# Output stage: relus in fours behind each chunk's root, the FFN one block sooner, the group norm of two groups on GpSimd, the last relus on VectorE

### What does this kernel compute?

```python
# x: (8, 2048, 1024), one batch element per core
mod = silu(c) @ wmod                      # sa, ca, ga, sb, cb, gb, each (8, 1, 1024)
h = layernorm(x) * (1 + ca) + sa
q, k, v = h @ W_q.T, h @ W_k.T, h @ W_v.T # 16 heads of 64
y = ((q k^T) * decay / 8) v               # per head, causal decay gamma**(t-s)
yn = groupnorm(y per head over all t) * gn_weight + gn_bias
x = x + ga * (yn @ W_o.T)                 # "x2"
h = layernorm(x) * (1 + cb) + sb
s = h @ Win + bin                         # (2048, 64)
r = relu(s[..., None] * W1 + b1)          # (2048, 64, 16)
g = sum(r * W2, -1) + b2
x = x + gb * (g @ Wout + bout)
```

### Which lines change?

In the loop of the output stage, ScalarE takes the root of chunk t first, then (odd t) ffn_g, then four of the eight relus of a pair (0 to 3 at odd t, 4 to 7 at even t), and then writes the normed chunk; before, all eight relus stood in front of the root at odd t. The FFN's matmuls move: ffn_in of pair p goes from behind out_proj 2p+4 to behind out_proj 2p+3, ffn_mid from 2p+6 to 2p+5, ffn_out of chunk t from out_proj t+7 to t+6, with the adds and the stores. The group norm's scale and shift of groups 2 and 3 goes from VectorE to GpSimd, ahead of its last four loads of x. In the tail, relu(5) goes into the loop, relu(6) is split around turned_2(15), and chunk 15's relus go to VectorE (eight multiply-adds from PSUM, one max). ps_s(15) and the second buffer ps_g1(14) change their places.

```diff
--- before.py
+++ after.py
@@ -81,7 +81,6 @@
 GN_AT = {POS["v", 4 * g, 0] + 9 + j: (g, j) for g in range(3) for j in range(8)}
 
 
-POOL_T = ()
 GN_LAST_AT = {93: (0, 4, 12, 14), 94: (4, 8, 12, 14)}
 FOLD_AT = {82 + j: j for j in range(8)}
 
@@ -204,7 +203,10 @@
 
 
     def ps_s(t):
-        return ps_b[:, 512:640] if t == 14 else psKV[:, 0:128]
+        return ps_b[:, 512:640] if t == 14 else ps_b[:, 0:128]
+
+    def ps_g1(t):
+        return psKV[0:64, 0:128] if t == 14 else psM[0:64, 0:128]
 
 
     def h2T(pr):
@@ -226,7 +228,7 @@
         + ["d_seq",
            "t_mod", "t_hT", "t_kT", "t_blk", "t_S", "t_Y", "t_P", "t_sbw", "t_gn",
            "t_A", "t_s", "t_g", "t_o", "t_h2",
-           "a_sil", "a_tab", "a_sd", "a_hn", "a_hT", "a_kT", "a_v", "a_y", "a_P", "a_gn", "a_r", "a_g", "a_h2", "p_hn"]
+           "a_sil", "a_tab", "a_sd", "a_hn", "a_hT", "a_kT", "a_v", "a_y", "a_P", "a_gn", "a_r", "a_g", "a_h2", "p_yn"]
     )
     S = {n: nc.alloc_semaphore(n) for n in sem_names}
     vm = {}
@@ -441,6 +443,16 @@
                 v.wait_ge(S["t_o"], t + 1)
                 done(v.tensor_add(xr(t), ps_o(t), xr(t)), ("out", t))
 
+            def relu_last():
+                v.wait_ge(S["t_s"], 9)
+                v.wait_ge(S["t_g"], 2)
+                hid8 = hid(7).rearrange("p (j t) -> p j t", j=8)[:, :, 128:256]
+                for j in range(8):
+                    done(v.tensor_scalar(hid8[:, j, :], ps_s(15), w1[:, j:j + 1],
+                                         b1f[:, j:j + 1], ALU.mult, ALU.add))
+                settle()
+                done(v.tensor_scalar_max(hid8, hid8, 0.0), "relu15")
+
             for t in range(NCH):
                 v.wait_ge(S[f"s_xr{t % 12}"], 16 * (t // 12 + 1))
                 v.wait_ge(S["t_A"], t + 1)
@@ -448,12 +460,13 @@
                 done(v.tensor_add(xr(t), ps[:], xr(t)), ("x2", t))
                 settle()
                 ln_stats(16 + t, xr(t))
-                if t >= 7:
-                    out_add(t - 7)
+                if 6 <= t < 15:
+                    out_add(t - 6)
                 ln_scale(16 + t)
-                if t in (1, 3):
-                    gn_apply(2 + t // 2)
-            for t in range(9, NCH):
+            for t in range(9, 12):
+                out_add(t)
+            relu_last()
+            for t in range(12, NCH):
                 out_add(t)
 
         @blk.scalar
@@ -582,28 +595,29 @@
                 sc.wait_ge(S["t_g"], 7 + t - 13)
                 if t == 14:
                     sc.wait_ge(S["t_o"], 12)
-                sc.activation(gT[1][0:64, 128 * (t - 14):128 * (t - 13)], psM[0:64, 0:128],
+                sc.activation(gT[1][0:64, 128 * (t - 14):128 * (t - 13)], ps_g1(t),
                               AF.Identity, bias=sm_sb[0:64, I_B2:I_B2 + 1],
                               scale=1.0).then_inc(S["a_g"], 1)
 
             for t in range(NCH - 1):
+                ln_sd(16 + t)
                 if t >= 5 and t % 2 == 1:
-                    relu((t - 5) // 2, 0, 8)
-                if t >= 6 and t % 2 == 0:
-                    ffn_g((t - 6) // 2)
-                ln_sd(16 + t)
-                if t not in POOL_T:
-                    ln2_apply(t)
-            relu(5, 0, 8)
+                    ffn_g((t - 5) // 2)
+                if t >= 3:
+                    if t % 2 == 1:
+                        relu((t - 3) // 2, 0, 4)
+                    else:
+                        relu((t - 4) // 2, 4, 8)
+                ln2_apply(t)
+            turned_2(14)
             ln_sd(31)
-            turned_2(14)
             ffn_g(5)
             ln2_apply(15)
-            relu(6, 0, 8)
+            relu(6, 0, 2)
             turned_2(15)
+            relu(6, 2, 8)
+            ffn_g(6)
             relu_1(14)
-            ffn_g(6)
-            relu_1(15)
             ffn_g1(14)
             ffn_g1(15)
 
@@ -647,16 +661,15 @@
             g.wait_ge(S["t_blk"], 96)
             for t in range(8, 12):
                 xr_load(t)
-            for t in range(NCH):
-                if t in POOL_T:
-                    g.wait_ge(S["d_seq"], vm[("rho", 16 + t)])
-                    if t >= 2:
-                        g.wait_ge(S[f"s_h2{(t - 2) % 8}"], 16 * ((t - 2) // 8 + 1))
-                    g.tensor_scalar(hn[t % 2][:], xr(t), rho[:, 16 + t:17 + t], nmr[:, 16 + t:17 + t],
-                                    ALU.mult, ALU.add).then_inc(S["p_hn"], 1)
-                if 8 <= t < 12:
-                    g.wait_ge(S[f"s_o{t - 8}"], 16)
-                    xr_load(t + 4)
+            g.wait_ge(S["d_seq"], vm[("yn", 1, 7)])
+            for gr in (2, 3):
+                for j in range(8):
+                    a = yj(j, 4 * gr, 4 * gr + 4)
+                    g.tensor_scalar(a, a, ga8[:, j:j + 1], gb8[:, j:j + 1],
+                                    ALU.mult, ALU.add).then_inc(S["p_yn"], 1)
+            for t in range(4):
+                g.wait_ge(S[f"s_o{t}"], 16)
+                xr_load(t + 12)
 
         @blk.sync
         def _(s):
@@ -673,24 +686,21 @@
             s.dma_start(iota_sb, io_d[:, :]).then_inc(S["s_io"], 16)
             for c in range(8, NCH):
                 x_load(c)
-            for t in range(NCH + 7):
+            for t in range(NCH + 6):
                 if t < NCH - 2:
                     p = t // 2
                     if t == 0:
                         s.wait_ge(S["t_blk"], NBLK)
                     if p >= 6:
                         s.wait_ge(S["t_s"], p - 5)
-                    if t in POOL_T:
-                        s.wait_ge(S["p_hn"], t + 1)
-                    else:
-                        s.wait_ge(S["a_hn"], 16 + t + 1 - len(POOL_T))
+                    s.wait_ge(S["a_hn"], 16 + t + 1)
                     s.dma_start_transpose(
                         h2T(p).rearrange("p (d t) -> p d t", d=8)[:, :, 128 * (t % 2):128 * (t % 2 + 1)],
                         hn[t % 2][:]).then_inc(S[f"s_h2{t % 8}"], 16)
-                if t >= 7:
-                    s.wait_ge(S["d_seq"], vm[("out", t - 7)])
-                    s.dma_start(out_d[128 * (t - 7):128 * (t - 6), :], xr(t - 7)).then_inc(
-                        S[f"s_o{(t - 7) % 12}"], 16)
+                if t >= 6:
+                    s.wait_ge(S["d_seq"], vm[("out", t - 6)])
+                    s.dma_start(out_d[128 * (t - 6):128 * (t - 5), :], xr(t - 6)).then_inc(
+                        S[f"s_o{(t - 6) % 12}"], 16)
             for b in range(12):
                 s.wait_ge(S[f"s_o{b}"], 32 if b < 4 else 16)
 
@@ -882,8 +892,10 @@
                 if tt >= 2:
                     t.wait_ge(S["d_seq"], vm[("x2", tt - 2)])
                 for j in range(8):
-                    if tt % 4 == 0:
+                    if tt in (0, 4):
                         t.wait_ge(S["d_seq"], vm[("yn", tt // 4, j)])
+                    elif tt in (8, 12):
+                        t.wait_ge(S["p_yn"], 8 * (tt // 4 - 2) + j + 1)
                     for hf in range(2):
                         mm = t.matmul(ps[:, 512 * hf:512 * (hf + 1)],
                                       ybf[:, 1024 * tt + 128 * j:1024 * tt + 128 * (j + 1)],
@@ -915,7 +927,9 @@
 
             def ffn_out(tt):
                 t.wait_ge(S["a_g"], tt // 2 + 1 if tt < 14 else tt - 6)
-                if 1 <= tt <= 9:
+                if tt == 0:
+                    t.wait_ge(S["a_y"], 16)
+                elif tt <= 9:
                     t.wait_ge(S["d_seq"], vm[("out", tt - 1)])
                 elif tt >= 10:
                     t.wait_ge(S["d_seq"], vm[("out", tt - 2)])
@@ -927,7 +941,7 @@
 
 
             def turn_2(tt):
-                t.wait_ge(S["a_hn"], 16 + tt + 1 - len(POOL_T))
+                t.wait_ge(S["a_hn"], 16 + tt + 1)
                 if tt == 14:
                     t.wait_ge(S["d_seq"], vm[("x2", 15)])
                 else:
@@ -939,8 +953,6 @@
 
             def ffn_in1(tt):
                 t.wait_ge(S["a_h2"], tt - 13)
-                if tt == 15:
-                    t.wait_ge(S["a_r"], 7)
                 for dc in range(8):
                     mm = t.matmul(ps_s(tt), windup[:, 128 * dc:128 * (dc + 1)],
                                   h2T(7)[:, 256 * dc + 128 * (tt - 14):256 * dc + 128 * (tt - 13)],
@@ -948,10 +960,14 @@
                 mm.then_inc(S["t_s"], 1)
 
             def ffn_mid1(tt):
-                t.wait_ge(S["a_r"], tt - 6)
-                t.wait_ge(S["a_g"], tt - 7)
+                if tt == 14:
+                    t.wait_ge(S["a_r"], 8)
+                    t.wait_ge(S["a_g"], 6)
+                else:
+                    t.wait_ge(S["d_seq"], vm["relu15"])
+                    t.wait_ge(S["a_g"], 7)
                 for j in range(8):
-                    mm = t.matmul(psM[0:64, 0:128], dg[:, 64 * j:64 * (j + 1)],
+                    mm = t.matmul(ps_g1(tt), dg[:, 64 * j:64 * (j + 1)],
                                   hid(7)[:, 256 * j + 128 * (tt - 14):256 * j + 128 * (tt - 13)],
```

(19 more changed lines are left out.)

### Where does the old version spend its time?

The page is one execution under the profiler, slowest core; times in us unless marked ns, Lnnn a source line. Parts: engine busy times, 40 slices in busy tenths (PEclk is TensorE's granted clock), DMA queues, the critical chain, the costliest instruction groups (busy, mean ns, idle before and its releaser), DMA issues.

```text
span 406.1 us, 7685 instructions; the slowest of 8 cores (402.9 to 406.1 us)
## 1 busy us (share of the span) xinstructions
PE 329.4 (81%) x2778; PEld 170.1 (42%) x2778; DVE 242.3 (60%) x504; ACT 166.4 (41%) x256; POOL 26.8 (7%) x52
## 2 busy tenths in 40 slices
PE   0041866999999999999989999999378779999644
PEld 0031323345555545565435545555233334444321
DVE  0151473456658587544784453985788867888434
ACT  1177036007743116644001344244203367666692
POOL 4035000000000000000020000020200000010000
PEclk9999998699999999999999999999779989999885
DMA  7999999999846470055019600050502213897435
GB/s 158 220 180 163 234 213 201 212 190 170 238 79 113 89 139 2 2 105 107 0 26 163 229 2 2 0 210 3 208 0 52 52 34 63 203 260 215 163 155 207
DMA packets 28084, 51.38 MB, mean 127 GB/s; under 512 B 18255, under 2 KB 18511, under 8 KB 25872
## 3 DMA queue, kind: packets, MB, share of 16 engines
q0 software_dynamic: 8656, 31.86, 39.6%
q1 hardware_dynamic: 18816, 17.59, 15.1%
q10 hardware_dynamic: 576, 1.45, 1.3%
HBM read 60.20 MB, written 8.39 MB: 169 GB/s over the span
## 4 chain that ended last, share of the span: by engine, by line
PE 56%; DVE 16%; DMA 11%; ACT 9%; issue 6%; DVEq 1%; SPq 0%; POOL 0%; ACTq 0%; POOLq 0%
PE ps_a L771 26%; PE ps_a L762 11%; DMA wq_sb<-wq 7%; ACT qf L552 5%; DMA xa<-x 4%; PE ps_b L790 3%; DVE lst L250 2%; PE psY L819 2%; PE psY L810 2%; DVE lst L251 2%; DVE xa L448 2%; PE psM L739 2%; PE psM L712 2%; DVE ybf L435 1%; PE ps_a L888 1%
## 5 line engine op out<-in xcount | busy, mean ns | idle before, releaser
L762 PE MATMUL ps_a<-hT,wq_sb 128*128 128x512 bf16 x256 | 64.2, 408 | 5.7 <-DVE hT L275 3.3
L355 DVE TENSOR_TENSOR st<-ps_b,kb_sb 128x512 bf16<-128x512 f32 x64 | 41.2, 685 | 33.9 <-PE ps_b L790 33.8
L771 PE MATMUL ps_a<-wv_sb,hT 128*128 128x512 bf16 x256 | 60.8, 380 | 0.0
L771 PE MATMUL ps_a<-wk_sb,hT 128*128 128x512 bf16 x256 | 58.4, 379 | 1.1 <-DVE kt L344 0.9
L470 ACT ACTIVATE sd<-mv,epst 128x1 f32<-128x1 f32 x32 | 9.6, 300 | 83.1 <-DVE mv L253 69.4
L762 PEld LDWEIGHTS ps_a<-hT,wq_sb 128*128 128x128 bf16 x256 | 25.6, 103 | 39.3 <-issue 15.0
L335 DVE SCALAR_TENSOR_TENSOR qf<-ps_a,kf_sb,tabq 128x512 bf16<-128x512 f32 x32 | 24.0, 749 | 29.9 <-PE ps_a L762 29.9
L517 ACT CAST vt<-ps_a 128x512 bf16<-128x512 f32 x32 | 18.8, 586 | 45.9 <-PE ps_a L771 45.9
L888 PE MATMUL ps_a<-wq_sb,ybf 128*128 128x512 bf16 x128 | 32.0, 407 | 6.6 <-DVE ybf L435 3.0
L771 PEld LDWEIGHTS ps_a<-wk_sb,hT 128*128 128x128 bf16 x256 | 24.2, 98 | 28.9 <-issue 2.4
L344 DVE TENSOR_TENSOR kt<-ps_a,kf_sb 128x512 bf16<-128x512 f32 x32 | 22.0, 686 | 19.6 <-PE ps_a L771 19.5
(11 more groups left out here) (121 smaller groups left out, 404.9 us busy)
## 6 DMA issues: line engine op xcount, KB each, us to landing
ybf<-wm POOLq DMA_DIRECT2D x12, 1024.0 KB, 14.2
xa<-x POOLq DMA_DIRECT2D x12, 512.0 KB, 18.4
xa<-x SPq DMA_DIRECT2D x10, 512.0 KB, 13.3
out<-xa SPq DMA_DIRECT2D x8, 512.0 KB, 3.1
wq_sb<-wq POOLq DMA_DIRECT2D x8, 256.0 KB, 34.1
wk_sb<-wk POOLq DMA_DIRECT2D x2, 1024.0 KB, 38.9
wv_sb<-wv POOLq DMA_DIRECT2D x2, 1024.0 KB, 52.7
wq_sb<-wo POOLq DMA_DIRECT2D x1, 2048.0 KB, 16.5
```

The source lines that it names most:

```text
L355: done(v.tensor_mul(st[c % 2][:, 1024 * gg + 512 * rnd:1024 * gg + 512 * (rnd + 1)], ps_b[:, 512 * gg:512 * (gg + 1)], mask), ("S", c, rnd))
L762: mm = t.matmul(ps, wq[:, 1024 * h + 128 * dc:1024 * h + 128 * (dc + 1)], hT[c % 3][:, 512 * dc:512 * (dc + 1)], start=(dc == 0), stop=(dc ...
L771: mm = t.matmul(ps, hT[c // 4 % 3][:, 512 * dc + 128 * i:512 * dc + 128 * (i + 1)], w[:, 4096 * h + 512 * dc:4096 * h + 512 * (dc + 1)], s ...
```

### How fast was the old version?

| what | value |
|---|---|
| time, median of 3 runs | 408.72 us |
| span of the profiled execution (slowest core) | 406.1 us |
| cores of that execution | 402.9 to 406.1 us |
| busy over the span: PE, DVE, ACT, POOL | 81%, 60%, 41%, 7% |
| start of x2 of chunks 0, 4, 6, 8, 14, 15 | 302.06, 322.48, 332.08, 341.68, 372.08, 377.62 us |
| start of the last add | 401.09 us |
| DMA transpose, median from issue to landing | 3.1 us |
| 342 to 350 us: PE, DVE, ACT busy; granted clock | 8.00, 6.33, 5.50 of 8 us; 1.00 |
| 382 to 390 us: the same | 5.75, 3.65, 5.18 of 8 us; 0.80 |
| 390 to 398 us: the same | 4.96, 1.23, 7.69 of 8 us; 0.63 |

### Did it help?

Run time went up by 1.5%.

The changed kernel takes 415.94 us (median of 4 runs, 413.63 to 417.15) against 408.58 us for the kernel before, run beside it (4 runs, 408.22 to 409.47): ratio 1.015, 95% interval 1.0115 to 1.0185. It is slower; 408.7 us had been forecast, and 411.8 us was the upper end of the range.

A forecast was written before the change was run, and what follows sets the result against it. It took VectorE to bound the kernel up to chunk 5, a longer relu and FFN loop from chunk 8 to 14, and ScalarE the tail; -2 + 3.6 - 1.7, about zero, gave 408.7 us, range 405.2 to 411.8.

The forecast's parts named there:

- The loop: Chunks 8 to 14: a pair takes 11.05 us instead of 10.13, 0.9 us more for each of four pairs, 3.6 us back.
- The transposes: First ffn_in, behind out_proj 3, waits for chunk 1's DMA transpose, 3.1 us from issue; the loop sum has no transpose term.
- The start: Up to chunk 5: two applies of 2.67 us leave VectorE, partly lost to ffn_in waits; x2 of chunk 6 about 2 us sooner.
- its way to the slower side: TensorE loses full clock through added waits, or GpSimd's sixteen operations stretch VectorE's; ends near 412 us; chance of slower 0.32.
- The tail: After the loop, ScalarE busy 7.69 of 8 us: relus leave it, 1.5 to 2 us won.
- two ScalarE stretches: Tail: chunk 15's relus, 2.94 us, leave ScalarE, and relu(5), 3.74 us, lies in the loop.
- The sum: Whole kernel: -2 (start) + 3.6 (loop) - 1.7 (tail), about zero; 408.7 us.

### Why was the prediction wrong?

**What made the kernel slower.** The new order of relus and FFN. Made with the new tail, but with the group norm left on VectorE, it took 418.04 us against 408.51 us for the kernel before in runs beside it, ratio 1.0221 (1.018 to 1.0262); the group norm's move alone took 406.55 us, ratio 0.9959. (x2 below is the add of out_proj to x; nmr is minus the mean times the reciprocal of the root, one small VectorE operation per chunk.) The order costs in two ways. First, the single PSUM buffer of ffn_in is read by relus 4 to 7, which now stand behind the root of the next even chunk, so the add, the statistics, the root, the relus, ffn_in, ffn_mid and the next out_proj form one loop of 10.97 us per pair. With those four relus put in front of the root the pair took 10.31 us and the kernel 411.76 instead of 415.94 us (ratio 1.0044 instead of 1.015). Second, ffn_in stands one block sooner behind its transposes and meets them before they land; with the stores of chunks 0 to 9 and the loads of chunks 12 to 15 cut to an eighth of their bytes, no transpose took over 3.7 us on any core instead of up to 7.3, chunks 6 to 14 took 43.9 us on all cores instead of 43.9 to 51.3, and the kernel 413.37 us. The ratio of that run, 1.0117 (1.0089 to 1.0145), overlaps the 1.015 (1.0115 to 1.0185) of the changed kernel; it is the stretches that show this second cost, not the time.

**The loop: right in its terms, compared with too low a base.** The prediction laid out this loop term by term and had 11.05 us; it is 10.97. It counted +3.6 us over four pairs; the loop itself gave 43.9 - 41.5 = +2.4. The base was too low: 10.13 us per pair came from chunks 8 to 14 of core 0, while on six other cores the pair from 6 to 8 took about 11.1 us before, and on core 7 12.2.

**The transposes: a step that failed, and the one that made the slowest core.** The prediction used the median of 3.1 us from issue to landing and let them cost nothing in the loop. The median was true (3.1 before and after), the tail decides: the slowest landing of a core was 5.5 to 7.3 us after the change. In the kernel before, landings of up to 9.0 us occurred and no ffn_in of any core waited for one, where by the order of the program one out_proj more lies between. With that block taken away such delays became idle TensorE, and on three cores the wait took the clock with it: on the slowest core one pair took 15.64 us, of which (1.87 - 1.03) + (1.91 - 1.06) + (4.71 - 3.63) = 2.8 us are matmuls at the lower clock. On another core a wait of 1.52 us was followed by an ffn_in of 1.03 us, at full clock. Mean over the cores 46.0 - 43.9 = 2.1 us, on the slowest 7.4. The metric takes the slowest core, and in the four executions that was core 2, 5, 7 and 7; the spread of the measured times (413.63 to 417.15) may well come from this, but that was not tested by itself.

**The start: wrong in sign, and the largest miss in the mean of the cores.** Forecast 2 us sooner at chunk 6, measured 2.1 us later in the mean. The two applies did leave VectorE's path, and in the kernel with the group norm moved alone chunk 6 came 2.6 us sooner. But on six of eight cores a 128x1 operation of VectorE with two tensors in SBUF was held 2.4 to 3.1 us beside GpSimd, and the first ffn_in waited 4.6 to 5.2 us for the transpose behind it, and the out_proj behind that ran partly at half clock (5.21 us on one of them). Written with one tensor input, the operation was held on no core, the first wait was 2.1 us, and the kernel took 413.2 us (ratio 1.0105, 1.0058 to 1.0152, which overlaps that of the changed kernel). The hold is not all of the miss. Without it chunk 6 came only 0.8 us sooner than before (29.2 us behind chunk 0, 27.9 to 29.6), and on the two cores of the changed kernel that were not held not at all (29.9 and 30.0). The group norm's move gained 4.2 us where nothing was held, but the waits of the first two ffn_in took most of that: with the group norm left on VectorE the new order alone put chunk 6 off by 2.9 us, the second ffn_in waiting 3.8 us for its relus. The prediction did name operations of VectorE stretched beside GpSimd, and TensorE's loss of its clock, as its way to the slower side, with 412 us; it gave them no term in the sum.

The Trainium skill, page SBUF — State Buffer, section "SBUF: two separate sides", says that VectorE and GpSimd share one pair of ports under an exclusive lock: a VectorE operation with two SBUF inputs and a GpSimd operation that reads SBUF exclude each other, and whichever starts first has the pair for its whole instruction. The runs agree on which form is held: with two SBUF inputs nmr took 2.39 us, with one input 0.21 us, and the adds with one operand in PSUM kept their 1.21 to 1.23 us beside GpSimd. They differ on how long: a wait for the one running GpSimd operation would have ended within 0.758 us, and the hold lasted over three of them.

**The tail: right in sign, too large.** Forecast about 1.7 us, measured 0.8 (28.9 to 28.1 us from x2 of chunk 14 to the last add). It had counted two ScalarE stretches off the path. Chunk 15's relus did leave ScalarE, but before they had run beside half of TensorE's last matmuls, and these, two ffn_mid and four ffn_out at half clock, stayed: from the end of chunk 14's relus to the last add it was 6.31 us on the slowest core, before 6.78. No run took the parts of the tail apart.

**The sum.** Forecast -2 + 3.6 - 1.7, about zero. Measured +2.1 (start), +2.4 (loop), +2.1 (late transposes), -0.8 (tail) = +5.8 us in the mean of the cores. Against the forecast the start missed by 4.1 us, the transposes by 2.1 (on the slowest core by 7.4), the loop by 1.2 the other way, the tail by 0.9. Another 1.0 us lies ahead of x2 of chunk 0, and the slowest core is further off from the mean than before. The 1.0 us is open: x2 of chunk 0 starts at 299.8 to 300.8 us in the five experiments as well, in the mean of the cores, with the group norm on GpSimd or not, and at 299.6 us before, where single cores lie between 297.9 and 302.1; no run was made for it.

### What carries over to other kernels?

When work is moved closer behind a DMA, compare the slack with the slowest landing of all cores under the traffic of that stretch, not with the median; an idle TensorE can pay twice, as here it came back at half clock behind some of the waits (2.40 us of waiting and 2.8 us of slower matmuls in one pair). When a part of a buffer's readers is put behind another stage's result, follow the buffer round: its release, the next writer, and what that writer's engine does next may close a loop longer than any engine's work. Before work is given to GpSimd, look for VectorE operations beside it that read two tensors from SBUF, however small: one of 0.16 us cost 2.4 us here, and writing it with one tensor input took that away.

### What did the runs show of the hardware?

A VectorE operation of 0.16 us with two SBUF inputs was held 2.39 us beside GpSimd's back-to-back tensor_scalar operations of 0.758 us each. That is over three of them, and the hold ended with the last of the sixteen (311.85 and 311.84 us); it was not let in between two. The same form one chunk earlier took only 0.61 us, and on two cores the second was not held at all, though GpSimd was at work. What decides whether it gets in was not tested.

The slowest landing of a transpose differs much by core within one execution: 5.4 to 9.0 us in the kernel before, 5.5 to 7.3 us after, while the median is 3.1 or 3.2 us on all of them; with the stores and loads cut to an eighth it is 3.2 to 3.7 us.
